# Two 1250-row embedding tables picked by a one-hot matmul, unsplit, in the first step of a DLRM tower

**Trace summary.** The page is one execution under the profiler, slowest core; times in us unless marked ns, Lnnn a source line. Parts: engine busy times, 40 slices in busy tenths (PEclk is TensorE's granted clock), DMA queues, the critical chain, the costliest instruction groups (busy, mean ns, idle before and its releaser), DMA issues.

```text
span 395.6 us, 7988 instructions
## 1 busy us (share of the span) xinstructions
PE 366.3 (93%) x3034; PEld 352.0 (89%) x3034; DVE 230.3 (58%) x707; ACT 159.8 (40%) x286; POOL 273.7 (69%) x293
## 2 busy tenths in 40 slices
PE   0879979999999989998999989999899999999986
PEld 0768869998999979998999979999899999999975
DVE  4799748950599018960499107970489505992120
ACT  2344243445423534345432534335333354225522
POOL 3777777777777777777777777777777777774020
PEclk9999999999999999999999999999999999999999
DMA  8996375634256343644255342643345342631220
GB/s 184 277 268 171 102 203 122 153 91 112 65 141 132 84 105 78 155 101 115 62 139 127 78 118 63 163 108 106 71 123 133 92 111 65 158 86 44 68 57 0
DMA packets 50073, 45.79 MB, mean 116 GB/s; under 512 B 30667, under 2 KB 41952, under 8 KB 50036
## 3 DMA queue, kind: packets, MB, share of 16 engines
q0 software_dynamic: 9152, 18.75, 19.6%
q1 hardware_dynamic: 29124, 16.18, 15.7%
q10 hardware_dynamic: 11760, 10.36, 11.0%
HBM read 39.27 MB, written 5.98 MB: 114 GB/s over the span
## 4 chain that ended last, share of the span: by engine, by line
POOL 43%; PE 39%; issue 14%; DMA 3%; ACT 1%; DVE 0%; POOLq 0%
POOL rows L315 43%; PE shared L626 14%; PE prods L709 11%; PE shared L660 4%; PE shared L638 4%; PE turned L693 3%; PE prods L638 1%; DMA rows<-in_tbl,gids 1%; DMA gids<-in_gather_ids 1%; PE shared L682 1%; DVE hid L552 0%; ACT hid L429 0%; ACT features L439 0%; ACT hid L423 0%; ACT hid L432 0%
## 5 line engine op out<-in xcount | busy, mean ns | idle before, releaser
L315 POOL DMA_INDIRECT rows<-in_tbl,gids x282 | 270.4, 959 | 90.4 <-issue 85.0
L568 DVE TENSOR_SCALAR onehot<-pids,row_id 125x256 fp32r<-125x256 int32 x552 | 172.0, 388 | 17.4 <-PE shared L626 12.6
L626 PE MATMUL shared<-onehot,halves 125*128 125x256 f32 x1152 | 151.6, 289 | 14.2 <-DVE halves L495 10.6
L626 PEld LDWEIGHTS shared<-onehot,halves 125*128 125x128 f32 x1152 | 143.5, 193 | 17.3 <-issue 11.2
L709 PEld LDWEIGHTS prods<-features 128*108 128x108 f32 x1024 | 100.2, 175 | 4.6 <-issue 2.9
L709 PE MATMUL prods<-features 128*108 128x108 f32 x1024 | 101.8, 259 | 1.7 <-ACT features L439 0.7
L451 ACT COPY products<-prods 108x864 f32<-108x864 f32 x64 | 56.2, 879 | 51.5 <-PE prods L709 51.5
L418 ACT COPY features<-shared 128x256 f32<-128x256 f32 x75 | 27.9, 373 | 114.3 <-PE shared L626 104.1
L548 DVE TENSOR_SCALAR hid<-hid,w_sb 128x256 f32<-128x256 f32 x8 | 3.2, 395 | 108.4 <-ACT hid L429 108.4
L693 PE MATMUL turned<-ident,rows 128*128 128x128 f32 x282 | 41.6, 275 | 9.0 <-DMA rows<-in_tbl,gids 8.7
L638 PE MATMUL shared<-x_half,w_half 128*128 128x256 f32 (+1 forms) x336 | 45.3, 287 | 0.0
(11 more groups left out here) (28 smaller groups left out, 82.1 us busy)
## 6 DMA issues: line engine op xcount, KB each, us to landing
pids<-in_pick_ids ACTq DMA_DIRECT2D x69, 128.0 KB
scratch<-products SPq DMA_DIRECT2D x62, 91.1 KB
rows<-in_tbl,gids POOLq DMA_INDIRECT x282
products<-in_tbl SPq DMA_DIRECT2D x10, 448.0 KB
x<-scratch SPq DMA_DIRECT2D x47, 52.0 KB
x<-in_bottom_t SPq DMA_DIRECT2D x8, 128.0 KB, 3.0
x<-scratch SPq DMA_DIRECT2D x47, 6.5 KB
hid<-in_w_pairs SPq DMA_DIRECT2D x3, 234.0 KB
```

Source lines behind the costliest of these rows:

```text
L315: pool.indirect_dma_start(rows[:, q % ROW_SLOTS, j * DIM:(j + 1) * DIM], None, tables[f][:, :], bass.IndirectOffsetOnAxis(ap=gids[:, s, t ...
L568: nc.vector.tensor_scalar(onehot[0:PICK_PART, w % ONEHOT_RING, :], ids[0:PICK_PART, :], row_id[0:PICK_PART, c:c + 1], None, ALU.is_equal). ...
L626: last = nc.tensor.matmul(dst, halves[0:PICK_PART, n, c, half, :], onehot[0:PICK_PART, (g * PICK_CHUNKS + c) % ONEHOT_RING, :], start=(hal ...
```

**Timings so far.**

| what | value |
|---|---|
| time, median of 3 runs | 396.25 us (396.2 to 397.3) |
| profiled execution | 397.47 us, of which the profile's span is 395.6 us |
| granted TensorE clock, mean | 1.0 of full speed |
| TensorE matmul busy | 366.3 us (93% of the span) |
| TensorE weight load busy | 352.0 us (89%) |
| VectorE busy | 230.3 us (58%) |
| ScalarE busy | 159.8 us (40%) |
| GpSimd busy | 273.7 us (69%) |
| chain that ended last | GpSimd 43%, TensorE 39%, issue 14%, DMA 3%, ScalarE 1% of the span |

**Reference program.**

```python
# ids: 2048 x 27; tbl_f: rows[f] x 128, rows[f] is 1000 (10 tables), 1250 (9), 12500 (7) or 125000 (1); all float32
e = stack([tbl_f[ids[:, f]] for f in range(27)], axis=1)         # 2048 x 27 x 128
inter = einsum('bfd,bgd->bfg', e, e)                             # all pairs of features of a sample
z = concatenate([bottom, strictly_lower_triangle(inter)], axis=1)  # 2048 x (128 + 351)
h = concatenate([z, bottom], axis=1)                             # 2048 x 607
h = relu(h @ W_top1 + b_top1)                                    # 512
h = relu(h @ W_top2 + b_top2)                                    # 256
y = h @ W_top3                                                   # 2048 x 1
```

**Change tried.** In step 0 two of the tables with 1250 rows are no longer gathered from but picked from, as 10 chunks of 125 rows in float32, without a split. A tile of step 0 so has 15 gathered features in place of 17, in four turns in place of five, and the step has 12 picks in place of 10. The two picks stand before and after that of the seventh table. Their tables lie where the hidden layer and the second layer's weights lie later, and, with two of the chunks, in the pair products' buffers. The first layer's weights, which are staged in the same place, are loaded after the second new pick. From step 1 on both tables are gathered from as before.

```diff
@@ -38,20 +38,36 @@
 PICK_CHUNKS = PICK_ROWS // PICK_PART
 
 PARTS = [(0, 112), (112, PICK_PART)]
-PICKED = [f for f in range(FEATURES) if ROWS[f] == PICK_ROWS][:NP]
+LARGE_ROWS, LARGE_CHUNKS = 1250, 10
+LARGE = [f for f in range(FEATURES) if ROWS[f] == LARGE_ROWS][:2]
+PICKED = [f for f in range(FEATURES) if ROWS[f] == PICK_ROWS][:NP] + LARGE
 
 GATHERED_TOO = range(1, 6)
-GATHERED = [f for f in range(FEATURES) if f not in PICKED] + PICKED[:1]
-SLOTS = GATHERED + PICKED[1:]
+GATHERED = [f for f in range(FEATURES) if f not in PICKED] + LARGE + PICKED[:1]
+SLOTS = GATHERED + PICKED[1:NP]
 NG = len(GATHERED)
 
 
+FIRST_PICKS = [*range(0, 6), NP, 6, NP + 1, *range(7, NP)]
 def gathers(tile):
-    return NG if tile // TILES in GATHERED_TOO else NG - 1
+    s = tile // TILES
+    return NG if s in GATHERED_TOO else NG - 1 if s > 0 else NG - 1 - len(LARGE)
 
 
 def picks_of(s):
-    return range(1 if s in GATHERED_TOO else 0, NP)
+    return FIRST_PICKS if s == 0 else range(1 if s in GATHERED_TOO else 0, NP)
+def chunks_of(n):
+    return PICK_CHUNKS if n < NP else LARGE_CHUNKS
+def feature_of(n):
+    return NG - 1 + n if n < NP else NG - 1 - len(LARGE) + n - NP
...
-FIRST_PIDS = range(PIDS_RING, NP)
+FIRST_PIDS = [g for g in range(PIDS_RING, len(FIRST_PICKS)) if FIRST_PICKS[g] < NP]
...
-TURNS = -(-NG // TURN_WIDTH)
...
-    return [("turn", tile, i) for i in range(TURNS)]
+    return [("turn", tile, i) for i in range(-(-gathers(tile) // TURN_WIDTH))]
+
+
+def turns_before(tile):
...
-        return (p[:4] + a[:2] + p[4:6] + a[2:4] + p[6:9] + a[4:] + p[9:] + woven(prods_of(t), b, 1)
+        return (p[:4] + a[:2] + p[4:6] + a[2:3] + p[6:10] + a[3:] + p[10:] + woven(prods_of(t), b, 1)
...
+RING_PIDS = [g for g in range(len(PICKS)) if g not in FIRST_PIDS]
+
+ONEHOTS = [(g, c) for g, (_, n) in enumerate(PICKS) for c in range(chunks_of(n))]
+FIRST_ONEHOT = {g: place for place, (g, c) in enumerate(ONEHOTS) if c == 0}
...
-        w2_sb = sb("w2_sb", [128, NC1, HIDDEN2], fp32)
+
+        block2 = sb("block2", [128, NC1 * UNIT + NC1 * HIDDEN2], fp32)
+        hid1 = block2[:, 0:NC1 * UNIT].rearrange("p (a b) -> p a b", a=NC1)
+        w2_sb = block2[:, NC1 * UNIT:].rearrange("p (a b) -> p a b", a=NC1)
...
+        large_first = PICK_CHUNKS
+        large = [(block2[:, table_size * n:table_size * (n + 1)].rearrange("p (c d) -> p c d", d=DIM),
+                  products[n][:, :, :, :].rearrange("p g j m -> p (g j m)")
+                  [:, per_buffer * table_size:per_buffer * table_size + (LARGE_CHUNKS - large_first) * DIM]
+                  .rearrange("p (c d) -> p c d", d=DIM)) for n in range(len(LARGE))]
...
+            nc.gpsimd.iota(large_id_i[:, :], pattern=[[1, LARGE_CHUNKS]], base=0,
+                           channel_multiplier=LARGE_CHUNKS).then_inc(iota_ready, 1)
...
+            def load_large(n):
+                rows_of = tables[LARGE[n]].rearrange("(p c) d -> p c d", p=PICK_PART)
+                for p0, p1 in PARTS:
+                    sp.dma_start(large[n][0][p0:p1, :, :], rows_of[p0:p1, 0:large_first, :]
+                                 ).then_inc(large_loaded[n], 16)
+                    sp.dma_start(large[n][1][p0:p1, :, :], rows_of[p0:p1, large_first:, :]
+                                 ).then_inc(large_loaded[n], 16)
+
             for n in range(STAGES):
                 load_table(n)
                 if n == 1:
                     sp.dma_start(gids[:, 1:, :], gather_ids[:, 1:, :]).then_inc(later_gids_loaded, 16)
+            load_large(0)
             for n in range(STAGES, NP):
+                if n == STAGES + 1:
+                    load_large(1)
 
                 sp.wait_ge(low_ready, STAGE[n] + 1)
                 load_table(n)
+
+            sp.wait_ge(shared_full, PLACE["pick", 0, NP + len(LARGE) - 1] + 1)
             sp.dma_start(w1_staged[0], w_bottom[0, :, :]).then_inc(w1_loaded[0], 16)
...
-                            sp.wait_ge(onehot_ready, NP * PICK_CHUNKS)
+                            sp.wait_ge(onehot_ready, FIRST_ONEHOT[len(FIRST_PICKS)])
...
-                    dst = features[:, :, :, NG - 1 + n, :].rearrange("d t m g -> d (t m) g")
+                    dst = features[:, :, :, feature_of(n), :].rearrange("d t m g -> d (t m) g")
                     nc.scalar.copy(dst, bank[:, 0:STEP].rearrange("d (g x) -> d x g", g=QUADS)).then_inc(shared_free, 1)
 
-                    if NP <= PICK_PLACE[s, n] + PIDS_RING < len(PICKS):
-                        load_pids(PICK_PLACE[s, n] + PIDS_RING)
+                    if PICK_PLACE[s, n] in RING_PIDS[:-PIDS_RING]:
+                        load_pids(RING_PIDS[RING_PIDS.index(PICK_PLACE[s, n]) + PIDS_RING])
...
-            def make_onehots(s, n, chunks=range(PICK_CHUNKS)):
+            def make_onehots(s, n, chunks=None):
                 g = PICK_PLACE[s, n]
+                row = row_id if n < NP else large_id
                 ids, loaded, value = pids_of(g)
                 dve.wait_ge(loaded, value)
-                for c in chunks:
-                    w = g * PICK_CHUNKS + c
+                for c in range(chunks_of(n)) if chunks is None else chunks:
+                    w = FIRST_ONEHOT[g] + c
                     if w >= ONEHOT_RING:
 
-                        before, used = divmod(w - ONEHOT_RING, PICK_CHUNKS)
-                        if used < PICK_CHUNKS - 1:
-                            dve.wait_ge(chunk_used, before * (PICK_CHUNKS - 1) + used + 1)
+                        before, used = ONEHOTS[w - ONEHOT_RING]
+                        if used < chunks_of(PICKS[before][1]) - 1:
+                            dve.wait_ge(chunk_used, FIRST_ONEHOT[before] - before + used + 1)
                         else:
                             dve.wait_ge(shared_full, PLACE[("pick",) + PICKS[before]] + 1)
                     nc.vector.tensor_scalar(onehot[0:PICK_PART, w % ONEHOT_RING, :],
                                             ids[0:PICK_PART, :],
-                                            row_id[0:PICK_PART, c:c + 1], None, ALU.is_equal).then_inc(onehot_ready, 1)
+                                            row[0:PICK_PART, c:c + 1], None, ALU.is_equal).then_inc(onehot_ready, 1)
...
                         make_onehots(0, n, range(ahead if n == 1 else 0, PICK_CHUNKS))
                         if n + 1 not in WHOLE and n + 1 < NP:
                             low_half(n + 1)
+                        if 5 <= n < 5 + len(LARGE):
+                            make_onehots(0, NP + n - 5)
                     for n in WHOLE:
...
             def pick(s, n, dst):
                 g = PICK_PLACE[s, n]
-                whole = s == 0 and n in WHOLE
-                if whole:
+                whole = s == 0 and n in WHOLE or n >= NP
+                if n >= NP:
+                    chunks = [part[0:PICK_PART, c, :] for part in large[n - NP] for c in range(part.shape[1])]
+                    pe.wait_ge(large_loaded[n - NP], 16 * 2 * len(PARTS))
+                elif whole:
+                    chunks = [staged[STAGE[n]][0:PICK_PART, c, :] for c in range(PICK_CHUNKS)]
                     pe.wait_ge(table_loaded[STAGE[n]], 16 * len(PARTS) * (n // STAGES + 1))
                 elif s == 0:
                     pe.wait_ge(low_ready, n + 1)
-                elif g == NP:
+                elif g == len(FIRST_PICKS):
                     pe.wait_ge(low_ready, NP)
-                for c in range(PICK_CHUNKS):
-                    pe.wait_ge(onehot_ready, g * PICK_CHUNKS + c + 1)
+                for c in range(chunks_of(n)):
+                    place = FIRST_ONEHOT[g] + c
+                    pe.wait_ge(onehot_ready, place + 1)
                     if whole:
-                        last = nc.tensor.matmul(dst, staged[STAGE[n]][0:PICK_PART, c, :],
-                                                onehot[0:PICK_PART, (g * PICK_CHUNKS + c) % ONEHOT_RING, :].bitcast(fp32),
-                                                start=(c == 0), stop=(c == PICK_CHUNKS - 1))
+                        last = nc.tensor.matmul(dst, chunks[c],
+                                                onehot[0:PICK_PART, place % ONEHOT_RING, :].bitcast(fp32),
+                                                start=(c == 0), stop=(c == chunks_of(n) - 1))
                     for half in range(0 if whole else HALVES):
                         last = nc.tensor.matmul(dst, halves[0:PICK_PART, n, c, half, :],
-                                                onehot[0:PICK_PART, (g * PICK_CHUNKS + c) % ONEHOT_RING, :],
+                                                onehot[0:PICK_PART, place % ONEHOT_RING, :],
                                                 start=(half == 0 and c == 0),
                                                 stop=(half == HALVES - 1 and c == PICK_CHUNKS - 1))
-                    if c < PICK_CHUNKS - 1:
+                    if c < chunks_of(n) - 1:
                         last.then_inc(chunk_used, 1)
                 return last
...
```

(29 more changed lines are left out.)

**Predicted.** TensorE paces early step 0, then GpSimd and TensorE are nearly level; 8.9 - 0.6 - 2.0 = 6.3 us of lateness against 6.3 us of vanished row waits sums to about zero: 396.3 us, range 393.8 to 399.2 us.

**After the run.** About level: a run takes 0.3% more time than it did.

The kernel after takes 397.34 us, median of 20 runs (396.06 to 399.92); the kernel before, timed beside it, 396.19 us (394.96 to 397.81, 20 runs). The ratio is 1.003, with a 95% interval of 1.0016 to 1.0044: slower by 1.15 us, three tenths of a per cent.

A forecast was written before the change was run, and what follows sets the result against it.

The forecast's parts named there:

- Two bounds alternate: TensorE paces about 35 to 55 us, then GpSimd and TensorE are nearly level to about 279 us; four gathers fewer save 5.0 us.
- 20 products cost 8.9 us on the path: Step 0 on TensorE: 20 added float32 chunk products at 0.447 us each, 8.9 us, since VectorE's one-hots keep ahead.
- 0.6 us of transposes: TensorE in step 0: four transposes fewer save about 0.6 us.
- 2.0 us of a row wait: TensorE in step 0: the wait of 1.96 us for the last turn's rows should vanish.
- The loads of the two tables: DMA queues full until 30 us: 1.28 MB more, 4.8 us of transfer; late tables could cost TensorE 3 us, about 399.3 us.
- All remaining row waits, 6.3 us, go: TensorE after its later entry into step 1: the remaining row waits, 8.3 - 2.0 = 6.3 us, should all vanish.
- 11.3 us better off against the rows: TensorE entering step 1: 5.0 us from GpSimd's saved gathers plus 6.3 us of its own lateness, more than the remaining waits.
- The sum is about zero: Whole kernel: 6.3 us of later entry into step 1 minus 6.3 us of vanished row waits; a bound moves to TensorE.

**Why the prediction was right, and which of its terms were off.**

The prediction was 396.3 us (393.8 to 399.2), with most weight on a change of under 0.3%; 397.34 us is within its range and 0.29% above the kernel before. In short: **the change slows TensorE in step 0, by 7.8 us in the profile, because 20 float32 products are put where TensorE already ran back to back; TensorE's waits for gathered rows in later steps, 6.3 us, vanish in exchange, since it now arrives later than the rows. The four gathers saved on GpSimd add nothing to that.** The timed median is slower by 1.15 us.

What shows it is one number. From the start of the second tile's pair products in step 0 to the end TensorE needs the same time in every kernel in which it does not wait for rows:

| kernel | second tile's pair products start | span ends | between | row waits between |
|---|---|---|---|---|
| before | 57.12 | 395.6 | 338.5 | 6.3 |
| four gathers saved, nothing picked for them | 55.22 | 390.6 | 335.4 | 3.7 |
| one table picked | 59.83 | 391.9 | 332.1 | 1.0 |
| one chunk of ten per new pick, casts later | 60.19 | 391.7 | 331.5 | 0 |
| the change, ScalarE's casts of the unsplit tables later | 63.12 | 394.3 | 331.2 | 0 |
| the change | 64.94 | 396.1 | 331.2 | 0 |
| the change, the four gathers issued again, unused | 65.47 | 396.6 | 331.1 | 0 |

About 331.2 us is what TensorE needs from there when its rows are in time. What a kernel takes beyond it is row waits, and up to 1.1 us more busy time (from there to the end TensorE was busy for 326.9 us before and 325.9 us after). The end is set by whichever comes later: step 0 on TensorE plus 331 us, or GpSimd's row of gathers.

Step by step:

- *Two bounds alternate, and GpSimd's gathers hold the steps before the change, so that four fewer are worth 4 x 1.25 = 5.0 us.* Right, but the 5.0 us is too large. With only the four gathers saved, and no picks for them, the kernel took 392.28 us, a ratio of 0.9907 (0.9871 to 0.9942): a fall of 3.7 us. In its trace the last row wait ends 5.0 us earlier (273.51, before 278.51 us), but 1.15 us of that is an earlier start of the first gather (5.04, before 6.19 us), which leaves 3.85 us. The Trainium skill, page "DMA: Bandwidth & Descriptors", section "SWDGE vs HWDGE vs iDMA", says that the descriptors of DMAs issued from GpSimd are computed by software on that engine; the traces agree as far as a gather holds GpSimd for 0.94 us or more, one after the other, whether or not TensorE uses its rows.
- *20 products cost 8.9 us on the path, less 0.6 us of transposes and 2.0 us of a row wait: 6.3 us later into the next step.* Right in the term, with something missing. With the casts of the unsplit tables moved behind the copies, TensorE starts the second tile's pair products 6.0 us later than before. The change as it stands starts them 7.8 us later; nearly all of the other 1.8 us comes from the next point (0.2 us stood ahead of the new picks already).
- *The loads of the two tables would be the way to a slower end, by 3 us.* In part. The DMA share is 0.98 from 30 to 40 us, where it was 0.61, and ScalarE stood 6.61 us behind the cast of a late table, so that TensorE waited 1.33 us for a bank. With the casts later the profiled start came 1.8 us earlier, but the time hardly moved (397.0 us, 12 runs; ratio 1.0034, where the change has 1.0030): in the median run the late table costs far less than in the profiled one. A second sign of the loads: with 18 of the 20 products left out the kernel took 393.2 us and TensorE gained 2.9 us, not 8.0. A table that arrived at 38.0 us held it for 2.70 us, and the granted clock behind that stop (0.50 from 40 to 42 us) took another 1.8 us.
- *All remaining row waits, 6.3 us, go, since TensorE is 11.3 us better off against the rows.* Right: none is left. But the two halves of the 11.3 us are not alike. With the four gathers given back to GpSimd, TensorE still did not wait for rows (397.6 us, ratio 1.0041, 1.0022 to 1.0061). TensorE's lateness, 8.35 us in that profile, covers the 6.3 us without the 5.0 us.
- *The sum is about zero.* The profiled spans say +0.5 us (7.8 us later, 7.3 us of it given back: 6.3 us as row waits, the rest as shorter busy time), the medians +1.15 us. That TensorE came 1.5 us later than forecast and got 1.0 us more back is luck: two misses that nearly cancel. The term that was mis-sized is most likely the 6.3 us, read from one execution. There the row indices landed late and GpSimd began at 6.19 us; in the six other profiles it began between 4.51 and 5.04 us. In 33 executions of the kernel before, timed with the experiments, the median span was 393.9 us, where the profiled one had 395.6 us; the median span of the change was 395.15 us. An execution whose gathers start earlier has fewer row waits to give back, so picking costs more there. That last step is argued from spans and starts; there is no trace of a median execution of the kernel before, so the cause of the 1.15 us stays open in part.

The first gather in the kernel before and in the kernel after:

```profile
6.19 1.23 POOL L315 DMA_INDIRECT rows<-in_tbl,gids  x1 [4.79 <-DMA gids<-in_gather_ids]
```

```profile
4.69 1.17 POOL L352 DMA_INDIRECT rows<-in_tbl,gids  x1 [3.25 <-DMA gids<-in_gather_ids]
```

The best witness for the two bounds is the size between: with one table in place of two the kernel took 393.8 us, ratio 0.9952 (0.9932 to 0.9972), where 0.994 had been worked out beforehand. One table moves work from the later bound to the earlier one until they nearly meet; the second table pushes TensorE past it.

**What to carry to other kernels.**

When two engines alternate as the bound, moving work from one to the other pays only until they meet: work out where that is and move so much, not all that fits. Here one table gained 0.5% and two lost 0.3%. Waits that vanish when the waiting engine is made later are not a gain, only the price of its lateness given back; to tell them from a gain, put the saved work back and see whether anything changes. Before a wait is used as a term of a sum, compare the span of the profiled execution with the median: here a start at least 1.15 us later on one engine had probably swelled the very waits that were to be given back. When an experiment leaves work out, look at the granted clock as well: here the gap that opened was followed by a stretch at 0.50 of full speed, which hid 1.8 us of what the work had cost.

**What the runs showed that was not expected.**

- The start of GpSimd's first gather hangs on one small load and differed between seven profiles by 1.7 us (4.51 to 6.19 us). In the kernel before, the chain that ended last goes back to this load (0.74 to 5.89 us) and on through the gathers; that a later load moves the end as far was not tried.
- The time of an execution beyond its span was 1.78 to 1.86 us in 33 executions of the kernel before, but 1.85 to 3.02 us in 20 of the kernel after, and 1.77 to 1.85 us in 10 with one table. So some of the 1.15 us (0.2 us by the medians, 1.82 and 2.04 us) lies outside the span, where no line of the profile shows it. It stood at 1.84 to 3.07 us in the two other kernels with both new picks whole, and at 1.77 to 1.86 us in 8 executions that load both tables but multiply one chunk of each: it goes with the products or their one-hots, not with the loads. Why was not tried.
- In 16 of the 33 executions of the kernel before, the mean granted clock was 0.991 to 0.996, and their median span 394.4 us; in the 17 others it was 0.999 or 1.0, and 393.5 us. None of the change's 20 was under 0.999. Against those 17 the change's median span of 395.15 us, from another set of executions, is 1.65 us longer, not 1.25 us.
